# First-head query and position tiles that outlive the tables stage, loaded from within it

### What does this kernel compute?

```python
def _L1_attn_ref(inputs, ln_gamma, ln_beta, Wq, bq, Wk, bk, Wv, bv, Wpos, u_bias, v_bias, Wout, bout):
    ...
    q = (x @ Wq + bq).reshape(B, S, H, dh)
    k = (x @ Wk + bk).reshape(B, S, H, dh)
    v = (x @ Wv + bv).reshape(B, S, H, dh)
    p = (pe @ Wpos).reshape(S, H, dh)
    content_score = jnp.einsum('bshd,bthd->bhst', q + u_bias, k)
    pos_score = jnp.einsum('bshd,thd->bhst', q + v_bias, p)
    pos_score = rel_shift(pos_score)
    score = (content_score + pos_score) / np.sqrt(D).astype(np.float32)
    attn = jax.nn.softmax(score, axis=-1)
    ctx = jnp.einsum('bhst,bthd->bshd', attn, v).reshape(B, S, D)
    return ctx @ Wout + bout
```

### What was edited?

Three tiles move out of the attention's memory into an object made before the tables stage and closed after the attention. In the tables stage SyncE loads the first head's biased queries after step 9, the halves shared between both kinds after step 11, and the first 3584 columns of the position rows after step 14 of 0 to 15. The attention loads the last 512 columns, and then the seven loads of content queries, keys and values as before. The object has two semaphores of its own, which the first position matmul waits for, and they are cleared, with a barrier, at the end of the attention.

```diff
--- before.py
+++ after.py
@@ -958,8 +958,45 @@
             in_pairs(dve, steps, step)
 
 
+class FirstHead:
+    def __init__(self, nc, ctx, seq):
+        m = Mem(nc, ctx, "first")
+        self.seq = seq
+        self.done = seq - TOK
+        self.qv = m.sb("qv", [P, 2, seq + 2], F16)
+        self.qh = m.sb("qh", [P, 2, seq + 2], F16)
+        self.p = m.sb("p", [P, 2, 2, seq + 2], F16)
+        self.q_in, self.p_in = m.sem("q_in"), m.sem("p_in")
+        ctx.callback(m.clear_semaphores)
+    def load_biased(self, sp, q_stored, q_tab):
+        for stored in q_stored:
+            sp.wait_ge(stored, 16 * (self.seq // TOK // 2))
+        for a in range(2):
+            sp.dma_start(self.qv[(1 - a) * HD:(2 - a) * HD, 0, 0:self.seq], q_tab[0, 4 + 2 * a, 0:HD, :]
+                         ).then_inc(self.q_in, 16)
+    def load_shared(self, sp, q_stored, q_tab):
+        for half, kind in ((0, 1), (1, 0)):
+            sp.dma_start(self.qh[half * HD:(half + 1) * HD, 0, 0:self.seq], q_tab[0, 4 * kind, 0:HD, :]
+                         ).then_inc(self.q_in, 16)
+    def load_places(self, sp, p_stored, p_tab):
+        for stored in p_stored:
+            sp.wait_ge(stored, 16 * (self.done // TOK))
+        for part in range(2):
+            for a in range(2):
+                sp.dma_start(self.p[a * HD:(a + 1) * HD, 0, part, 2:2 + self.done], p_tab[part, 0, 0:HD, 0:self.done]
+                             ).then_inc(self.p_in, 16)
 def tables_phase(nc, batches, seq, x, gamma, beta, wq, bq, wk, bk, wv, bv, wpos_t, u_bias, v_bias, pe_tab,
-                 identity, q_tab, k_tab, v_tab, p_tab):
+                 identity, q_tab, k_tab, v_tab, p_tab, ahead):
     per_b = seq // TOK
     steps = batches * per_b
     assert 2 * per_b == steps
@@ -1066,6 +1103,12 @@
                 if t + XB < steps:
                     load(t + XB)
                 store(t)
+                if t == per_b + 1:
+                    ahead.load_biased(sp, q_stored, q_tab)
+                if t == per_b + 3:
+                    ahead.load_shared(sp, q_stored, q_tab)
+                if t == steps - 2:
+                    ahead.load_places(sp, p_stored, p_tab)
             for p in range(2):
                 for s in (q_stored[p], k_stored[p], v_stored[p], p_stored[p]):
                     sp.wait_ge(s, 16 * (steps // 2))
@@ -1840,7 +1883,7 @@
                 op.then_inc(out_made, 1)
 
 
-def flash_phase(nc, seq, batches, q_tab, k_tab, v_tab, p_tab, g_tab, identity, ctx_out):
+def flash_phase(nc, seq, batches, q_tab, k_tab, v_tab, p_tab, g_tab, identity, ctx_out, ahead):
     tiles = seq // P
     heads = batches * NH
     n_tiles = heads * tiles
@@ -1859,12 +1902,10 @@
         m = Mem(nc, ctx, "f")
         id_sb = m.sb("id", [P, P])
         qc_sb = m.sb("qc", [P, 2, seq], F16)
-        qv_sb = m.sb("qv", [P, 2, seq + 2], F16)
-        qh_sb = m.sb("qh", [P, 2, seq + 2], F16)
+        qv_sb, qh_sb, p_sb = ahead.qv, ahead.qh, ahead.p
         k_sb = m.sb("k", [P, 2, seq], F16)
         k_lo = m.sb("k_lo", [P, 2, seq // 2], F16)
         v_sb = m.sb("v", [P, 2, tiles, VW], F16)
-        p_sb = m.sb("p", [P, 2, 2, seq + 2], F16)
         g_sb = m.sb("g", [P, W])
         s_sb = m.sb("s", [P, RING, CH])
         hi_sb = m.sb("hi", [P, 2, 8, P], F16)
@@ -1976,7 +2017,11 @@
                 sp.dma_start(s_sb[:, n % RING], skewed(g_tab, t % 4, c * CH, CH)).then_inc(pos_in[n % RING], 16)
 
             sp.dma_start(id_sb[:], identity).then_inc(const_in, 16)
-            for i in range(15):
+            for part in range(2):
+                for a in range(2):
+                    sp.dma_start(p_sb[a * HD:(a + 1) * HD, 0, part, 2 + ahead.done:2 + seq],
+                                 p_tab[part, 0, 0:HD, ahead.done:seq]).then_inc(p_in[0], 16)
+            for i in range(8, 15):
                 load_piece(0, i)
             for n in range(N + 3):
                 if n < N:
@@ -1998,8 +2043,12 @@
                 h, b = head_of(g)
                 B = (i + 1) * P
                 if i == 0 and c == 0 and not low_rows:
-                    pe.wait_ge(qv_in[g % 2], 32 * (g // 2 + 1))
-                    pe.wait_ge(qh_in[g % 2], 32 * (g // 2 + 1))
+                    if g == 0:
+                        pe.wait_ge(ahead.q_in, 64)
+                        pe.wait_ge(ahead.p_in, 64)
+                    else:
+                        pe.wait_ge(qv_in[g % 2], 32 * (g // 2 + g % 2))
+                        pe.wait_ge(qh_in[g % 2], 32 * (g // 2 + g % 2))
                     pe.wait_ge(p_in[h % 2], 64 * (h // 2 + 1))
                 if n >= 1 and not low_rows:
                     pe.wait_ge(g_copied, n)
@@ -2229,9 +2278,12 @@
     window_phase(nc, batches, height, width, qk_t, v_rows, win_mask, identity, ctx0)
     layer0_mlp_phase(nc, n, x, ctx0, w_proj, b_proj, norm2_w, l0_ff1_w, l0_ff1_b, l0_ff2_w, l0_ff2_b, identity, x1)
 
+    first = ExitStack()
+    ahead = FirstHead(nc, first, seq)
     tables_phase(nc, batches, seq, x1, gamma, beta, wq, bq, wk, bk, wv, bv, wpos_t, u_bias, v_bias, pe_tab,
-                 identity, q_tab, k_tab, v_tab, p_tab)
-    flash_phase(nc, seq, batches, q_tab, k_tab, v_tab, p_tab, g_tab, identity, ctx_out)
+                 identity, q_tab, k_tab, v_tab, p_tab, ahead)
+    flash_phase(nc, seq, batches, q_tab, k_tab, v_tab, p_tab, g_tab, identity, ctx_out, ahead)
+    first.close()
     ffn_phase(nc, batches, seq, x1, ctx1, w_out, b_out, wr, br, ff1_w, ff1_b, ff2_w, ff2_b, identity, prefix, out)
```

### What does the profiler show before the change?

The page is one execution under the profiler, slowest core; times in us unless marked ns, Lnnn a source line. Parts: engine busy times, 40 slices in busy tenths (PEclk is TensorE's granted clock), DMA queues, the critical chain, the costliest instruction groups (busy, mean ns, idle before and its releaser), DMA issues. The chain is left out here.

```text
span 5054.4 us, 111111 instructions
## 1 busy us (share of the span) xinstructions
PE 4617.2 (91%) x42376; PEld 3103.1 (61%) x42376; DVE 3894.2 (77%) x7484; ACT 3937.8 (78%) x4967; POOL 618.5 (12%) x680
## 2 busy tenths in 40 slices
PE   7777769586999999999999999999999999978996
PEld 4455556352666666666666666666666666655664
DVE  7666745494888888888888888888888888867667
ACT  4355534253999999999999999999999999964452
POOL 3233323251000000000000000000000000001110
PEclk9888889797999999999999999999999999999998
DMA  6666623378999999999999999999999999961112
GB/s 189 195 155 157 160 92 111 106 252 256 341 358 360 352 357 359 339 350 357 352 359 363 351 343 357 353 352 357 364 339 352 361 347 339 340 237 46 41 33 67
DMA packets 530843, 1376.89 MB, mean 272 GB/s; under 512 B 49281, under 2 KB 253953, under 8 KB 525249
## 3 DMA queue, kind: packets, MB, share of 16 engines
q1 hardware_dynamic: 520064, 1357.88, 77.9%
q0 software_dynamic: 8192, 8.40, 0.5%
q10 hardware_dynamic: 2112, 4.19, 0.2%
HBM read 720.11 MB, written 650.18 MB: 271 GB/s over the span
## 5 line engine op out<-in xcount | busy, mean ns | idle before, releaser
L2126 DVE TENSOR_TENSOR f_lo<-f_t_ps,f_hi 128x512 f16<-128x512 f32 x2048 | 1319.7, 686 | 362.3 <-ACT f_hi L2170 308.1
L2176 ACT ACTIVATE f_s<-f_s,f_neg_max 128x1024 f32<-128x1024 f32 x1024 | 1171.7, 1144 | 1.3 <-DVE f_neg_max L2119 1.3
L2068 PE MATMUL f_t_ps<-f_id,f_s 128*128 128x128 f32 x8192 | 1122.8, 280 | 9.4 <-DVE f_lo L2126 9.4
L2164 ACT ACTIVATE f_g<-f_g_ps 128x1024 f32<-128x1024 f32 x1024 | 1050.1, 1025 | 96.8 <-PE f_g_ps L2023 56.4
L2068 PEld LDWEIGHTS f_t_ps<-f_id,f_s 128*128 128x128 f32 x8192 | 874.8, 141 | 377.0 <-issue 299.1
L2170 ACT ACTIVATE f_hi<-f_t_ps 128x1024 f16<-128x1024 f32 x1024 | 1050.1, 1025 | 13.6 <-PE f_t_ps L2068 12.8
L2112 DVE CUSTOM_DVE_ANT_0 f_s<-f_s_ps,f_s,f_run_max 128x1024 f32<-128x1024 f32 x768 | 979.7, 1276 | 25.2 <-PE f_s_ps L2058 12.7
L2016 PE MATMUL f_g_ps<-f_p,f_qv 128*128 128x512 f16 (+1 forms) x2240 | 618.1, 365 | 39.2 <-DMA f_qh<-q_tab 31.7
L2080 PE MATMUL f_o_ps<-f_v,f_hi 128*128 128x129 f16 x8192 | 650.8, 221 | 0.4 <-ACT f_hi L2170 0.4
L2050 PE MATMUL f_s_ps<-f_k,f_qc 128*128 128x512 f16 x2048 | 611.9, 380 | 19.5 <-DVE f_run_max L2112 18.6
L2080 PEld LDWEIGHTS f_o_ps<-f_v,f_hi 128*128 128x128 f16 x8192 | 563.4, 98 | 12.1 <-ACT f_hi L2170 0.5
(11 more groups left out here) (225 smaller groups left out, 5877.1 us busy)
## 6 DMA issues: line engine op xcount, KB each, us to landing
f_s<-g_tab SPq DMA_DIRECT2D x1024, 512.0 KB, 5.9
g_tab<-f_g SPq DMA_DIRECT2D x768, 512.0 KB, 4.8
g_tab<-f_g SPq DMA_DIRECT2D x256, 576.0 KB, 4.5
win_k<-qk_t SPq DMA_DIRECT2D x64, 448.0 KB, 10.1
qk_t<-qkv_qk_o SPq DMA_DIRECT2D x32, 512.0 KB, 4.5
q_tab<-tab_qo SPq DMA_DIRECT2D x16, 1024.0 KB, 4.5
win_v<-v_rows SPq DMA_DIRECT2D x128, 110.0 KB
v_tab<-tab_vo SPq DMA_DIRECT2D x16, 516.0 KB
```

What stands on the lines that cost most here:

```text
L2068: tr = nc.tensor.transpose(t_ps[:, k, :], s_sb[:, n % RING, k * P:(k + 1) * P], id_sb[:])
L2126: nc.vector.tensor_tensor(lo_sb[:, n % 2, ks], t_ps[:, ks], hi_sb[:, n % 2, ks], ALU.subtract).then_inc(lo_half, 1)
L2164: nc.scalar.activation(g_sb[:, c * CH:(c + 1) * CH], g_ps[:], ACT.Copy).then_inc(g_copied, 1)
L2176: nc.scalar.activation(s_sb[:, n % RING], s_sb[:, n % RING], ACT.Exp, bias=neg_max[:, t % 2:t % 2 + 1], scale=sc).then_inc(exped, 1)
```

### How long did it take before?

| | us |
|---|---|
| time, median of 3 runs | 5066.53 (5065.58 to 5067.83) |
| the profiled execution: time | 5056.13 |
| its span | 5054.4 |
| PE busy | 4617.2 (91%) |
| ACT busy | 3937.8 (78%) |
| DVE busy | 3894.2 (77%) |

### What did the forecast say?

The prediction took the DMA loads queued ahead of the first position matmul to bound the attention's start. Its terms, 18.3 - 6 - 1.5 - 1 = 9.8 us saved, gave 5057 us, 8 times in 10 between 5049 and 5065.

### Did it help?

Change in run time: -0.25%.

| | before | after |
|---|---|---|
| time, median of 9 runs | 5069.01 (5065.58 to 5076.82) | 5057.93 (5049.42 to 5065.13) |
| ratio of the times | | 0.9975, 95% interval 0.9965 to 0.9986 |
| the profiled execution: time | 5056.13 | 5065.13 |

What follows compares the result with a forecast made beforehand.

Steps and rivals of the forecast that it cites:

- The transfer term: At the attention's start, the queue ahead of the first position matmul loses 3.93 MB, 18.3 us at 215 GB/s.
- the first score reduction would move with the matmul: At the attention's start, the matmul and the position store behind the loads can both come 18.3 us earlier after the handover.
- The slip of the handover: From tables to attention: 1.84 MB of position rows issued ahead of the last step's stores delay the handover, estimated 6 us.
- Late activation rows: In the table steps, activation rows queued behind the query reads may come late: 0 to 4 us, centre 1.5.
- The second set of semaphores and its barrier: Clearing a second set of semaphores, with its barrier, was said to cost about 1 us.
- The sum: Over the whole change: 18.3 - 6 - 1.5 - 1 = 9.8 us gained.
- The chances: For the kernel's time: faster by over 0.2% (below 5056.4) 0.45; within 0.2% 0.50; slower by over 0.2% 0.05.

### Why was the prediction nearly right?

- **The main cause of the outcome.** The change is 8.6 to 12.7 us faster (ratios 0.9983 and 0.9975 in two comparisons, whose intervals reach from 2.5 to 17.7 us) because 3.93 MB of the eight loads that stood ahead of the first position matmul no longer do. That matmul came 22.9 us after the first attention load and now comes 4.9 us after it. The handover slips by 5.7 us and the table steps by 0.8, so it runs 11.5 us earlier. Moving the four query loads alone brought it 9.4 us earlier and the time to 0.9985 of before, moving the position rows alone 1.9 us earlier and the time to 0.9997; keeping all loads in the attention and moving only the tiles gave 1.0003.
- **The transfer term was right.** The prediction divided those bytes by 215 GB/s, a rate read from the trace while exactly such loads were landing, and had 18.3 us; the traces show 18.0. That the first score reduction would move with the matmul was right as well: it came 10.9 us earlier, as the store of position scores behind the loads now waits in a shorter queue too.
- **The slip of the handover was right.** Position rows issued ahead of the last stores were put at 6 us; the first attention load came 5.7 us later behind the last store (6.2 in a second profile). With the same reads issued two steps earlier the slip was 0.0 us, and the first matmul 17.1 us earlier than before instead of 11.5. With the position rows moved alone, the last store was issued 184.3 us after the start of the table steps, as before, and the attention's first load still came 5.7 us later behind it. So it is the queue and not the waits or issues of SyncE. The Trainium skill, "DMA: Bandwidth & Descriptors", section "Queues, rings and completion order", says that on each DMA engine descriptors are consumed in the order of the ring. The slip, and its absence with the reads issued earlier, agree with that.
- **Two small costs were put too high.** Late activation rows were given 1.5 us: the vector engine did wait 3.2 us for them, but the steps moved only 0.76. The second set of semaphores and its barrier were given 1 us; from the last finished tile to the first load of the next stage it took 7.4 us against 6.9, and 7.4 as well with only the tiles moved.
- **The sum.** Predicted 9.8 us. With the sizes of the traces it is 18.0 - 5.7 - 0.8 - 0.4 = 11.1 us. The two comparisons lie on both sides of that, with 10.6 between them, or 0.21%. That the forecast of 5057 us and the measured 5057.93 agree within 1 us is luck: the forecast started from a median of 5066.53 for the kernel before, nine runs gave 5069.01, and ten more of the change gave 5061.52.
- **What was missed.** The prediction had no term for TensorE's clock, which stands at 0.50 from the handover on. In the first profile of the change it was full 27 us after the first matmul and the first finished tile gained 5 us more than the transfers give; in a second one it took 43 us, and the extra was gone. With zeros multiplied ahead of the first wait in the kernel before, and no transfer changed, the clock was full 26 us after the first matmul and the stretch from the first running maximum to the first finished tile was 28.7 us against 33.6. So the clock is worth about 5 us at the first finished tile, and it differs between executions of the same kernel; nothing shows that the change moves it one way.
- **The chances.** Half was given to a change within 0.2% and a little less to a faster one by more. The first comparison came out at 0.25%, the second at 0.17%: the true effect lies about on that bound, as the sum had said.
- **What stays open.** With the position rows loaded two steps earlier the first finished tile came 16.9 us earlier, but the time was 0.9983 of before, a gain of 3.5 to 13.7 us. In the kernel with the zeros the first tile gained 5.4 us and the time nothing. Whether an earlier start is partly lost again in the 3260 to 3284 us of the attention, or only in the spread of single executions, was not settled. The loss does not arise at the handover: from the first to the ninth finished tile all eight traces took 101.7 us, so each kept its lead (at the ninth tile still 15.8 us in the first profile of the change, and 16.8 with the position rows two steps earlier). Nor does it need a moved load: from the first to the last finished tile it took 3284.0 us where only the tiles had been moved, 24 us more than before, in a kernel whose time was 1.0003 of before.

### What carries over to other kernels?

When one engine's queue carries both the next stage's loads and this stage's stores, price a load moved ahead of a barrier by what it delays there: moved into steps with room 2.1 MB of queries saved 9.4 us, moved in front of the last stores 1.84 MB of position rows gave back 5.7 us of 7.6. Issued two steps earlier, as soon as their data was stored, they gave nothing back at the first matmul, though the time showed no more gain for it. So check which steps really store what is loaded. And read a small gain from a landmark near the change, counted from another just before it, when whole executions of one kernel differ by more than the gain.

### What did the runs show of the hardware that was not expected?

- The return of the full clock after an idle handover is not the same from one execution to the next: 27 and 43 us after the first matmul in two profiles of one kernel, whose TensorE was busy for 10.71 and 10.78 of the first 20 us. In the kernel with only the position rows moved it rose 21 us after the first matmul, fell again at 24, and rose for good at 41.5.
- Loads of 64 rows of 8 KB moved 210 to 218 GB/s with the DMA engines full (share 1.02 to 1.03), and the stretch behind them, with stores and reads of position scores among it, 391 GB/s at a share of 1.02.
- Waits of 3.2 us in all on the engine that was busy 39.65 of 40 us cost the steps 0.76 us.
